# Early sines and probability turns, written-out loops and a new VectorE order in a two-layer transformer kernel

## The diff under test

Four things are changed, and what is computed stays the same.

1. ScalarE takes the eight copies of weight columns and the sines ahead of the clears of `kz`, `ks`, `qs`, `one_rows`, `mrow` and `vs`; before, they came behind them.
2. TensorE turns the probabilities (`turn_probs`) ahead of the turn of the sines; before, behind it.
3. Every remaining hardware loop (`Fori`) becomes a Python loop that writes its iterations out: the first norm's and its loads', the search's 15 steps on VectorE and TensorE, the attention's 14 iterations on every engine, the expert block's.
4. In the second layer's VectorE program the helpers are split (`silu` into `gated`, `silu` and `weigh`; `router` into `gate_sum`, `compare_lower`, `compare_upper` and `choose`; `feature` into `feature_max` and `feature_less`; and so on), and the slot calls the pieces in another order, so that other instructions stand between many that depend on each other. The instructions themselves are the same.

The diff's core; the loops of the norm, of the loads and of the experts change in the same way as the two shown, and the split helpers hold the instructions and waits of those before:

```diff
         dve.wait_ge(vec, c.n + BASE)
-        with dve.Fori(0, STEPS) as i:
+        for i in range(STEPS):
             own = Chain(dve, bits_own, i * 6)
             own.link(dve.tensor_tensor(cand_i[:, :], best_i[:, :].broadcast_to([P, DIGITS]), bits_i[:, :],
...
-    def sum_counts(pe):
-
-        same = field(core, "same_expert")
+    def turn_probs(pe):
+
         pe.wait_ge(probs_ready, 1 + BASE)
         for q in range(4):
             last = pe.transpose(ps[:, q * P:(q + 1) * P],
                                 probs[:, 16 * q:16 * q + 16, :].rearrange("p t e -> p (t e)"), ident)
         last.then_inc(turned, 1)
-        with pe.Fori(0, STEPS) as i:
+
+    def sum_counts(pe):
+
+        same = field(core, "same_expert")
+        for i in range(STEPS):
             pe.wait_ge(counted, DIGITS * i + DIGITS + BASE)
             pe.matmul(ps_n[:, 0:DIGITS], same, count[:, :], start=True, stop=True).then_inc(summed, 1)
 
...
     period(0)
-    with eng.Fori(0, (BATCH - 4) // 2) as i:
+    for i in range((BATCH - 4) // 2):
         for par in (1, 0):
...
         def _(act):
             choice.exp_probs(act)
+            for u, name in enumerate(("wk", "wq")):
+                for g in range(G):
+                    act.activation(wkq[:, u].rearrange("p (j d g) -> p j d g", d=HD, g=G)[:, :, :, g],
+                                   field(core, name)[:, g * P:(g + 1) * P].rearrange("p (j r d) -> p j r d", j=4, r=4)[:, :, 0, :],
+                                   ACT.Copy).then_inc(turned_w, 1)
+            act.wait_ge(reduced, 9 + BASE)
+            act.activation(pe_t[:, :], ang[:, :], ACT.Sin).then_inc(pe_ready, 1)
             act.wait_ge(nought_ready, 1 + BASE)
             nothing = lambda n: nought[:, :].broadcast_to([P, n])
             for par in range(2):
...
         @block.tensor
         def _(pe):
+            choice.turn_probs(pe)
             pe.wait_ge(pe_ready, 1 + BASE)
             for t in range(2):
...
+            def gate_sum(r):
+
                 wide = field(core, "gate_b")[:, r.cyc * E1:(r.cyc + 1) * E1].unsqueeze(1).broadcast_to([P, GROUP, E1])
-                other = gb[:, :, :].unsqueeze(2).broadcast_to([P, GROUP, E1, E1])
-                this = gb[:, :, :].unsqueeze(3).broadcast_to([P, GROUP, E1, E1])
+                dve.wait_ge(read[GATE], r.b + 1 + BASE)
+                dve.tensor_tensor(gb[:, :, :], g[:, :, :], wide, ALU.add).then_inc(route, 1)
+
+            other = gb[:, :, :].unsqueeze(2).broadcast_to([P, GROUP, E1, E1])
+            this = gb[:, :, :].unsqueeze(3).broadcast_to([P, GROUP, E1, E1])
+
+            def compare_lower(r):
+                dve.wait_ge(route, 9 * r.b + 1 + BASE)
+                dve.tensor_tensor(above[:, :, :, 0, :], other, this, ALU.is_ge).then_inc(route, 1)
+
+            def compare_upper(r):
...
             def slot(k, prev, run, nxt, far):
-                if k == 7 and nxt:
-                    router(nxt)
-                if k == 0 and run:
-                    routed(run)
                 r, x = behind(k, 1, prev, run)
                 if r:
+                    gated(r, x)
+                if k == 3 and prev:
+                    finish(prev)
+                if k == 5 and nxt:
+                    values(nxt, 0)
+                if k == 7 and nxt:
+                    gate_sum(nxt)
+                if r:
                     silu(r, x)
-                r, x = behind(k, 2, prev, run)
-                if r and x == STEPS - 1:
-                    gather(r)
+                if k == 0 and run:
+                    lead_weight(run)
+                if k == 3 and prev:
+                    rms_norm(prev, (0,))
+                if k == 5 and nxt:
+                    values(nxt, 1)
+                if k == 6:
+                    kv_mask(run)
+                if k == 7 and nxt:
+                    compare_lower(nxt)
+                if r and x >= NS:
+                    weigh(r, x)
+                if k == 0 and run:
+                    both_weights(run)
+                if k == 0 and prev:
+                    denominators(prev)
+                if k == 1 and prev:
+                    gather(prev)
+                if k == 3 and prev:
+                    rms_norm(prev, (1, 2, 3))
+                if k == 5 and nxt:
+                    lower_rows(nxt)
+                if k == 6 and nxt:
+                    logits(nxt)
+                if k == 7 and nxt:
+                    compare_upper(nxt)
+                    choose(nxt)
+                if k == 2 and nxt and nxt.cyc == 0:
+                    statistics(nxt)
+                if k == 3 and nxt and nxt.cyc == 0:
+                    norm(nxt)
+                i = {0: 0, 1: 1, 2: 2, 4: 3}.get(k) if run else None
+                if i is not None:
+                    feature_max(run, i)
+                if k == 0 and prev:
+                    inverses(prev)
+                if k == 2 and nxt and nxt.cyc == 0:
+                    moments(nxt)
+                if i is not None:
+                    feature_less(run, i)
                 if k == 0 and prev:
                     normalise(prev)
-                if k == 3 and prev:
-                    finish(prev)
-                    rms_norm(prev)
-                if nxt and nxt.cyc == 0:
-                    if k == 2:
-                        moments(nxt)
-                    if k == 3:
-                        norm(nxt)
-                if k == 5 and nxt:
-                    values(nxt)
-                    lower_rows(nxt)
-                if k == 6:
-                    kv_mask(run)
-                    if nxt:
-                        logits(nxt)
-                if run and k in (0, 1, 2, 4):
-                    feature(run, {0: 0, 1: 1, 2: 2, 4: 3}[k])
 
             over_runs(dve, head, slot)
```

More of the change, by code:

```diff
@@ L150, in over_chunks @@
     first(Chunk(0, 0))
-    with eng.Fori(0, halves - 1) as i:
+    for i in range(halves - 1):
         body(Chunk(i, 0), Chunk(i, 1))
@@ L193, in _ @@
             load(Chunk(0, 1))
-            with sp.Fori(0, TILES // CHUNK // 2 - 1) as i:
+            for i in range(TILES // CHUNK // 2 - 1):
                 for par in range(2):
@@ L304, in norm_block @@
     release(nc, held)
-Parts = collections.namedtuple("Parts", "shift_probs search limit pick place exp_probs sum_counts sum_ties sum_slots slots_ready")
+Parts = collections.namedtuple("Parts", "shift_probs search limit pick place exp_probs turn_probs sum_counts sum_ties sum_slots slots_ready")
 def choice_parts(nc, core, ctx, held, ps, ps_n, room):
@@ L508, in sum_slots @@
         pe.matmul(ps_n[:, :], field(core, "ones"), flat(work), start=True, stop=True).then_inc(placed, 1)
-    return Parts(shift_probs, search, find_limits, pick, place, exp_probs, sum_counts, sum_ties, sum_slots, slots_ready)
+    return Parts(shift_probs, search, find_limits, pick, place, exp_probs, turn_probs, sum_counts, sum_ties, sum_slots, slots_ready)
 class Batch:
@@ L802, in _ @@
             prepare(1, 1)
-            with sp.Fori(0, BATCH // 2 - 1) as i:
+            for i in range(BATCH // 2 - 1):
                 for par in range(2):
@@ L936, in _ @@
             act.activation(vs[:, :, :, :, :].rearrange("p a t h r -> p (a t h r)"), nothing(4 * HEADS * 32), ACT.Copy).then_inc(zeroed, 1)
[L937 to L943, removed]
             act.wait_ge(setup, 17 + BASE)
@@ L1136, in over_slot_tiles @@
     pairs = (SLOT_TILES - 3) // 2
-    with eng.Fori(0, pairs) as i:
+    for i in range(pairs):
         for u in (1, 2):
@@ L1683, in logits, with choose @@
                                   ALU.add).then_inc(read[GATE], 1)
-            def router(r):
-                own = Chain(dve, route, 9 * r.b)
+            def gate_sum(r):
                 wide = field(core, "gate_b")[:, r.cyc * E1:(r.cyc + 1) * E1].unsqueeze(1).broadcast_to([P, GROUP, E1])
-                other = gb[:, :, :].unsqueeze(2).broadcast_to([P, GROUP, E1, E1])
-                this = gb[:, :, :].unsqueeze(3).broadcast_to([P, GROUP, E1, E1])
+                dve.wait_ge(read[GATE], r.b + 1 + BASE)
[6 more added lines that the diff above has]
+            def compare_upper(r):
+                dve.wait_ge(route, 9 * r.b + 1 + BASE)
+                dve.tensor_tensor(above[:, :, :, 1, :], other, this, ALU.is_gt).then_inc(route, 1)
+            def choose(r):
+                own = Chain(dve, route, 9 * r.b + 3)
                 pairs = above[:, :, :, :, :].rearrange("p t e s x -> p t (e s x)")
                 mask = lower_upper[:, :, :, :].rearrange("p e s x -> p (e s x)").unsqueeze(1).broadcast_to([P, GROUP, 2 * E1 * E1])
[L1693 to L1696, removed]
+                dve.wait_ge(route, 9 * r.b + 3 + BASE)
                 own.link(dve.tensor_tensor(pairs, pairs, mask, ALU.mult))
@@ L1702, in router, with lead_weight, both_weights, gated @@
                 dve.tensor_reduce(top[:, :], gb[:, :, :], AX.X, ALU.add).then_inc(tanh_in, 1)
-            def routed(r):
```

(65 more changed lines are left out.)

## The program it belongs to

```python
xn = layernorm(x)
x = x + L0_attn(xn) + L0_ffn(xn)
xn = layernorm(x)
x = x + L1_attn(xn) + L1_ffn(xn)

# L0_attn: x + positional sines, softmax(Q K^T) V, output projection, layer norm
# L0_ffn: the experts choose
probs = softmax(xt @ Wg)                      # 8192 tokens x 8 experts
_, top_idx = top_k(probs.T, T // E)           # each expert takes 1024 tokens
tok2exp = argmax of the chosen, else of probs
out = weight * (gelu(xt @ W1[e]) @ W2[e])     # e = tok2exp of the token

# L1_attn, per sequence of 512 tokens and head
comb = (dn @ proj.T) - norm_sq
feat = exp(comb - max(comb)) / sqrt(64) + EPS
out  = (q_feat @ (k_feat^T v)) / (q_feat @ sum(k_feat) + EPS)

# L1_ffn, for j in two cycles
gate = xf @ router_W[j] + router_b[j]
ids  = top_k(gate + gate_bias[j], 2)
w    = softmax of gate over the two chosen
h    = xf @ Wup[e] + bup[e]
eo   = (silu(h @ Wg[e] + bg[e]) * h) @ Wdown[e] + bdown[e]
y    = xf + sum(w * eo) + shared experts
xf   = y * rsqrt(mean(y*y) + EPS) * norm_w[j]
```

## The kernel as it stood

| | |
|---|---|
| median time of 3 runs | 2082.07 us (2081.54 to 2082.41) |
| profiled execution, its own time | 2083.43 us |
| its span in the profile | 2081.6 us |
| mean granted TensorE clock | 0.973 of full |
| instructions | 42856 |
| busy: TensorE, VectorE, ScalarE, GpSimd | 1786.3, 1749.2, 1168.7, 569.4 us |

### One profiled run, no edit

One profiled execution on the slowest core, in us unless ns is written; L12 is line 12 of the kernel. 1 busy time (PEld: TensorE's weight loads), 2 busy tenths in 40 slices (PEclk: granted clock), 3 DMA queues, 4 the chain that ended last, 5 costly groups with the idle time before them and its releaser, 6 DMA issues.

```text
span 2081.6 us, 42856 instructions
## 1 busy us (share of the span) xinstructions
PE 1786.3 (86%) x12976; PEld 1327.1 (64%) x12976; DVE 1749.2 (84%) x3785; ACT 1168.7 (56%) x1861; POOL 569.4 (27%) x801
## 2 busy tenths in 40 slices
PE   7124999999999995874999999989999999999997
PEld 6112565555555653764777777767777777777775
DVE  6468888888888883444999999999999999999997
ACT  3300555555555553432776766666767676666675
POOL 3100344444444443004022121131221211303210
PEclk9995999999999997996999999999999999999999
DMA  4302333333333321652323332323232323332322
GB/s 159 120 13 68 104 107 108 97 102 108 106 96 103 109 86 31 167 157 53 96 81 104 84 107 78 102 86 99 82 108 84 101 86 94 91 93 87 102 88 67
DMA packets 162664, 198.39 MB, mean 95 GB/s; under 512 B 18704, under 2 KB 105712, under 8 KB 162272
## 3 DMA queue, kind: packets, MB, share of 16 engines
q1 hardware_dynamic: 158368, 188.17, 30.4%
q0 software_dynamic: 4160, 8.53, 1.5%
HBM read 125.15 MB, written 54.53 MB: 86 GB/s over the span
## 4 chain that ended last, share of the span: by engine, by line
DVE 23%; PE 19%; issue 7%; ACT 4%; DMA 1%; POOL 1%; DVEq 0%; SPq 0%; POOLq 0%; ACTq 0%
PE s_ps_d L2085 6%; DVE s_gh L1715 5%; DVE s_gh L1725 4%; DVE s_h L1730 3%; PE s_ps_c L1999 2%; DVE s_fmax L1750 2%; ACT s_h L1867 1%; PE s_ps_u L135 1%; PE s_ps_u L137 1%; PE s_ps_u L136 1%; PE s_ps_n L2031 1%; DVE s_h L1721 1%; PE s_ps_c L1990 1%; DVE s_acc L1735 1%; PE s_ps_d L2094 1%
## 5 line engine op out<-in xcount | busy, mean ns | idle before, releaser
L844 DVE TENSOR_REDUCE a_mx<-a_ps_a 128x2 f32<-128x512 f32 x512 | 328.8, 683 | 65.4 <-PE a_ps_a L1023 61.5
L956 ACT ACTIVATE a_ex<-a_ps_s 128x1024 f32<-128x1024 f32 x256 | 261.9, 1024 | 185.4 <-PE a_ps_s L1044 182.5
L2085 PEld LDWEIGHTS s_ps_d<-pack,s_h 128*128 128x128 f32 x2048 | 255.3, 191 | 100.0 <-DVE s_h L1730 56.4
L2085 PE MATMUL s_ps_d<-pack,s_h 128*128 128x128 f32 x2048 | 281.4, 280 | 36.7 <-DVE s_h L1730 21.9
L1867 ACT ACTIVATE s_h<-s_ps_u,s_half_ub 128x512 f32<-128x512 f32 x256 | 176.1, 688 | 178.2 <-PE s_ps_u L137 178.2
L1872 ACT ACTIVATE s_th<-s_ps_g,s_half_b 128x512 f32<-128x512 f32 x256 | 174.9, 683 | 66.7 <-PE s_ps_g L137 40.4
L1023 PE MATMUL a_ps_a<-a_kz,a_qs 128*128 128x512 f32 x512 | 187.7, 432 | 25.2 <-DVE a_mx L844 8.8
L1715 DVE SCALAR_TENSOR_TENSOR s_gh<-s_ps_g,s_gate_b,s_h 128x512 f32<-128x512 f32 x256 | 190.3, 743 | 1.6 <-ACT s_h L1867 1.2
L1044 PE MATMUL a_ps_s<-a_qm,a_kz 128*128 128x256 f32 x1024 | 191.2, 309 | 0.0
L1059 PE MATMUL a_ps_o<-a_ex,a_vs 128*32 128x256 f32 x2048 | 163.6, 391 | 3.4 <-ACT a_ex L956 1.3
L1750 DVE TENSOR_REDUCE s_fmax<-s_ps_c 128x16 f32<-128x1024 f32 x128 | 155.4, 1214 | 8.3 <-PE s_ps_c L1999 8.3
(11 more groups left out here) (324 smaller groups left out, 3791.5 us busy)
## 6 DMA issues: line engine op xcount, KB each, us to landing
s_wide_w<-wide_dram SPq DMA_DIRECT2D x192, 256.0 KB, 3.4
s_rows<-kq_dram SPq DMA_DIRECT2D x96, 256.0 KB, 4.0
stack<-a_halves SPq DMA_DIRECT2D x64, 256.0 KB, 2.0
a_kz<-a_ks SPq DMA_DIRECT2D x256, 64.0 KB, 2.1
a_ks<-stack SPq DMA_DIRECT2D x96, 128.0 KB, 2.7
a_qs<-stack SPq DMA_DIRECT2D x96, 128.0 KB, 2.6
kq_dram<-s_kq_hi SPq DMA_DIRECT2D x32, 256.0 KB, 3.6
kq_dram<-s_kq_lo SPq DMA_DIRECT2D x32, 256.0 KB, 3.6
```

Of the source, the lines that this page charges most:

```text
L844: dve.tensor_reduce(mx[:, r.par, t, 4 * g + 2 * jp:4 * g + 2 * jp + 2], ps_a[place % 2][:, :].rearrange("p (h k) -> p h k", h=2), AX.X, AL ...
L956: act.activation(ex[:, u % 2], ps_s[u % 2][:, :].rearrange("p (j q) -> p j q", j=4), ACT.Exp).then_inc(exped, 1)
L2085: last = pe.matmul(ps_d[:, tiles(t)], h2[:, x % 2, tiles(t)], step(x)[4], start=x == 0 and t == 0, stop=x == STEPS - 1 and t == GROUP - 1, ...
```

## Measured

The edit saved 1.6% of the run time.

| | before | after |
|---|---|---|
| median time | 2082.11 us (2081.54 to 2082.41) | 2050.81 us (2043.75 to 2051.48) |
| ratio, with its 95% interval | | 0.9843 (0.9828 to 0.9858) |
| span of the profiled execution | 2081.6 us | 2049.5 us |
| instructions | 42856 | 39280 |
| VectorE busy, TensorE busy | 1749.2, 1786.3 us | 1711.8, 1780.5 us |

The kernel is 31 us faster. The forecast was 72 us (2010 us, 1982 to 2042), so the direction was right and the size was not.

A forecast was written before the change was run, and what follows sets the result against it. The prediction took TensorE to bound attention and VectorE the second layer. Setup 13, search 6, attention 12, other loops 3 and second layer 38 summed to 72 us less, giving 2010 us, range 1982 to 2042.

The forecast's parts named there:

- The setup: Before the search: four transposes of the probabilities, turned first, let the search start near 69 us, about 13 us earlier.
- The search: In VectorE's 15 search steps: each opens with a 0.49 us wait no dependency needs; written out, it loses about 6 us.
- The attention's loops: Attention, 14 iterations: TensorE's 15.7 us idle ahead of the score weights taken for the loop's turn; 12 us counted.
- all the other loops: Loops outside search and attention, mostly waiting for transfers: written out, they gain 3 us.
- The price of a dependency: Second layer, VectorE: a dependency costs 0.12 us; separating about 15 pairs a run over 32 runs saves 58 us.
- How much of it reaches the end: Second layer: of VectorE's 58 us saving 38 us is kept, as earlier pieces will wait for TensorE, itself 92% busy.
- The waits that the prediction named: Second layer: pieces that now come earlier, above all the values of slot 5, will wait for TensorE.
- The other side: Second-layer waits cost 67 us against 58 saved, attention's code fetching eats the setup's gain: near 2092 us; slower 0.03.

## Afterwards

### Why the prediction was right in direction and wrong in size

The main cause of the gain: 30.5 of the 32.1 us between the two profiled spans lie outside the second layer's runs, in the earlier search, its written-out steps and the other written-out loops. With the second layer's old VectorE order put back, and the rest of the change kept, the kernel took 2051.8 us against 2050.8 us for the whole change and 2082.1 us before. By the stretches, some 13 us of it are the earlier probabilities, 7 us the search, 6 us the attention and 5 us the experts.

The main cause of the miss: the new VectorE order saved 59.6 us of VectorE's time, as forecast, and 58.0 us of it turned into waits, because TensorE's work and a round trip of the keys and queries through DRAM took nearly as long as VectorE's.

Point by point:

- **The setup, 13 us forecast.** The prediction said that VectorE would have the turned probabilities 13 us sooner. It was 13.2 us; the clears that came later held up nothing, since the search runs long after them.
- **The search, 6 us forecast from 0.49 us ahead of each of 15 steps.** It was 6.8 us; a step repeats every 3.68 us where it was 4.13. The Trainium skill, in "Runtime: NRT & Kernel Launch", section Instruction fetch mechanics, says that a taken branch to code outside the fetched window forces a fetch. The gains in the search (0.45 us a step) are of the kind that it leads one to expect, but no run here tells a fetch from the loop's own register instructions.
- **The attention's loops, 12 us forecast.** This step failed: the prediction took 15.7 us of unexplained idle time ahead of the score weights for 14 turns of the loop. With no loop left it is 15.6 us. It is idle time of the weight loads, which overlap the matmuls; the score matmuls of the same line had no idle time ahead of them before the change (first row below), so TensorE did not stand still there. The list of weight-load waits in the attention, before and then after, has 38 waits of up to 0.4 us, where 14 turns would have made 14.

```profile
L1044 PE MATMUL a_ps_s<-a_qm,a_kz 128*128 128x256 f32 x1024 | 191.2, 309 | 0.0
...
PEld a_ps_s L1044 <- issue: 15.7, 38, 0.4
```

```profile
PEld a_ps_s L1048 <- issue: 15.6, 38, 0.4
```

  The attention did gain 5.6 us, about half of the 12, and not at the turn of the loop alone: by the starts of the score matmuls in both traces, each of the two sequences of an iteration took 19.05 to 19.09 us before and about 18.87 us after. TensorE's idle time in the attention fell from 27.3 to 22.0 us, in small waits; which engine's instructions made the difference, no run isolates. The expert block gave another 5 us where 3 us had been allowed for all the other loops.
- **The price of a dependency, 0.12 us for about 15 pairs in each of 32 runs, 58 us of VectorE.** This was right: without its waits for other engines VectorE took 1084.3 us before and 1024.7 us after, and by the trace some 14 pairs were parted in each run. The Trainium skill, in "VectorE: DVE Perf Modes", section The DRAIN you can't avoid, reports that eight copies took as long with a semaphore after each as with one after the last. The trace of the kernel before differs where the second instruction waits for the first's semaphore: 0.73 us from start to start against 0.61 us behind an instruction of the same length. The measurement decides.
- **How much of it reaches the end, 38 us kept.** This is the step that failed most: it was 1.6 us. The prediction read VectorE as the limit because its commonest instruction hardly ever waited, and took TensorE's 92% of busy time for room. It did not ask how far behind the next thing in the turn of a run was. VectorE saved 1.9 us in each of 32 runs, while the rows for the features lay ready a median of only 0.83 us before TensorE used them.
- **What the next thing is.** First, keys and queries go out to DRAM and come back in another layout, 3.70 and then 5.17 us in one turn of the trace, between two pieces of VectorE's work. The old order filled this time and the new one doesn't: with the feature rows loaded from a region that nothing in this layer writes, so that they wait for no store, the new order took 2034.7 us in place of 2050.8, and the old order 2050.1 in place of 2051.8. Second, beneath that, TensorE and its turns with VectorE: with such rows and one of three up matmuls left out as well (59 us of TensorE's queue) the kernel took 2012.3 us against 2034.7.
- **The waits that the prediction named.** It expected the values of slot 5, put earlier, to wait for TensorE, and they did: 21.0 us, of about 20 us set aside in all. It did not see the features' 25.8 us, nor the 7.4 us of the denominators and the 4.4 us of the norm.
- **A wait's length is not its price.** After the change TensorE waited 23.6 us for `normalise`, which had been put behind a feature's two instructions of 1.2 us. With `normalise` ahead of the feature again the kernel took 2041.9 us, 8.9 us less, though the single times of the two overlap; with rows that wait for no store the same edit changed nothing (2034.5 against 2034.7 us), and TensorE waited 13.9 us for the next piece of VectorE's work. Most likely the edit helped because VectorE normalised while it stood waiting for the feature; that reading is argued from the waits and was not tried on its own.
- **The other side.** The prediction put finish, values and mask at 0.7 us of waiting each in every run. For the values that is what came (21.0 us over 31 runs); for the mask it was 0.8 us in all, and for the finish next to nothing. Straight-line code was named as a danger, at 2 us in each of the attention's iterations; none of it shows in the written-out stretches, which are all as long as before or shorter, but for 0.8 us in the stretch of the first norm. Set against the 22 us of its other gains, the terms named there add up to about 2097 us, not 2092.

What stays open: how TensorE's full queue and the latency between TensorE and VectorE share the rest of the second layer, as leaving out matmuls shortens both; and how much of the wait for the round trip comes from the store going out later, 0.63 us after the keys' high halves are made where it was 0.18 us, since it stands in SyncE's queue behind a load that waits for `weigh`.

### What to carry to other kernels

Before pricing a saving on the busiest engine, lay one turn of the steady state side by side for every engine and transfer, and keep no more of the saving than the distance to the next longest of them; here a lead of less than 1 us a run was hidden behind an engine that hardly ever waited. Work that happens to lie between a transfer's issue and its use is what hides the transfer, so it is worth trying to fill that time with independent work ahead of the first wait. Unexplained idle time is put down to a loop only if its count fits the loop's turns, and only if it is the engine's own and not that of weight loads that run beside its matmuls.

### What the runs showed of the hardware

Written out, VectorE's search gained 0.45 us a step and the attention 0.2 us a sequence (19.07 to 18.87 us). The profile page's instruction transfers grew from 71 and 65 packets to 106 and 95, and no stretch became slower by more than 0.8 us. An instruction of VectorE that depends on the one ahead of it started 0.12 us later than one that doesn't; with 450 such pairs fewer in a second layer of 1085 us, VectorE's time without waits fell by 60 us.
